# Edge loop of a graph-attention layer: pick matrices of 32 columns, fp32 expansion over 32 rows, GpSimd only gathers

**Profiler page.** How to read it: one execution, slowest core, us unless ns; L and a number is a source line. 1 busy time by engine, 2 the same in 40 slices (tenths; PEclk the granted TensorE clock), 3 DMA queues, 4 the chain that set the end, 5 groups by cost and what they waited for, 6 DMA issues and landing times. The chain is left out here.

```text
span 2900.8 us, 44997 instructions
## 1 busy us (share of the span) xinstructions
PE 2475.7 (85%) x9333; PEld 1524.7 (53%) x9333; DVE 2474.3 (85%) x4881; ACT 1535.6 (53%) x4794; POOL 1951.6 (67%) x2132
## 2 busy tenths in 40 slices
PE   4999997888988899898898898898999557877776
PEld 2888885444555555555555555555555334444443
DVE  7997775898998898899999998988988469898987
ACT  1222222666766677667667676676677013333333
POOL 2111112887888888888888888888886058888886
PEclk9999998899999999999999999999999579999998
DMA  5333333888888888888888888888886243333332
GB/s 144 126 135 125 132 129 133 296 281 272 283 279 277 279 277 282 277 283 280 282 276 283 283 283 280 276 287 283 285 270 215 75 114 124 128 110 128 114 124 81
DMA packets 221821, 623.12 MB, mean 215 GB/s; under 512 B 31048, under 2 KB 47605, under 8 KB 221693
## 3 DMA queue, kind: packets, MB, share of 16 engines
q0 software_dynamic: 138768, 484.59, 50.3%
q1 hardware_dynamic: 82925, 137.36, 13.9%
HBM read 549.16 MB, written 85.79 MB: 219 GB/s over the span
## 5 line engine op out<-in xcount | busy, mean ns | idle before, releaser
L940 POOL DMA_INDIRECT kv<-kv_rows,idx x840 | 945.0, 1125 | 218.3 <-issue 200.6
L1093 PE MATMUL bank<-wv,pick 128*128 128x512 f32 x1680 | 936.0, 643 | 2.6 <-POOL wv L948 2.6
L1003 ACT ACTIVATE wv<-kv,zm 128x64 f32<-128x64 f32 x3360 | 833.7, 336 | 10.9
L1129 DVE TENSOR_TENSOR prod<-kv,bank 128x512 f32<-128x512 f32 x840 | 570.2, 679 | 137.2 <-PE bank L1066 89.6
L1141 DVE TENSOR_REDUCE score<-prod 128x8 f32<-128x512 f32 x840 | 565.4, 673 | 22.8 <-issue 22.8
L1095 PEld LDWEIGHTS bank<-zm,pick 128*128 128x128 f32 x1680 | 334.9, 199 | 435.4 <-issue 435.4
L1064 PE MATMUL bank<-q_g,expand 128*128 128x512 f32 x840 | 420.6, 501 | 80.5 <-DVE q_g L1134 56.2
L982 ACT ACTIVATE away<-bank,minus_p 128x512 bf16<-128x512 f32 x210 | 142.8, 680 | 500.2 <-PE bank L1053 500.2
L948 POOL TENSOR_TENSOR wv<-kv,zm 128x512 f32<-128x512 f32 x315 | 338.5, 1075 | 18.7 <-ACT zm L1024 10.9
L1066 PE MATMUL bank<-q_g,expand 128*128 128x512 f32 x840 | 348.1, 414 | 0.0
L1093 PEld LDWEIGHTS bank<-wv,pick 128*128 128x128 f32 x1680 | 299.9, 199 | 83.6 <-issue 27.4
(11 more groups left out here) (222 smaller groups left out, 3800.4 us busy)
## 6 DMA issues: line engine op xcount, KB each, us to landing
parts<-part_sb SPq DMA_DIRECT2D x105, 264.0 KB, 5.4
kv_rows<-kv_out SPq DMA_DIRECT2D x49, 512.0 KB, 2.9
kv<-kv_rows,idx POOLq DMA_INDIRECT x840, 5.7
xt<-in_x_dram SPq DMA_DIRECT2D x49, 256.0 KB, 3.2
q_rows<-q_out SPq DMA_DIRECT2D x49, 256.0 KB, 2.0
x_one<-in_x_dram SPq DMA_DIRECT2D x49, 256.0 KB, 2.8
x_two<-in_x_dram SPq DMA_DIRECT2D x49, 256.0 KB, 3.8
out_dram<-o_sb SPq DMA_DIRECT2D x49, 256.0 KB, 2.1
```

The costliest lines, as they stand in the source:

```text
L940: g.indirect_dma_start(out=kv[a.slot][:, j, :], out_offset=None, in_=kv_rows[:, :], in_offset=bass.IndirectOffsetOnAxis(ap=idx[a.slot][:, ...
L1003: last = act.activation(wv[j][:, cols], kv[b.slot][:, j, DM + h * DK:DM + (h + 1) * DK], ACT.Copy, scale=zm[b.slot][:, j, h:h + 1])
L1093: pe.matmul(SUMS[b.half][:, :], pick[b.slot][:, j, :], wv[j][:, :], start=j == 0, stop=j == GT - 1).then_inc(sums_done, 1)
L1129: v.tensor_tensor(out=prod[(c.slot * GT + j) % 3][:, :], in0=kv[c.slot][:, j, 0:DM], in1=EXPANDED[j % 2][:, :], op=ALU.mult).then_inc(prod ...
```

**Old kernel.**

| | us |
|---|---|
| kernel, median of 3 runs | 2914.06 (2911.03 to 2916.51) |
| the profiled execution, span from first to last instruction | 2900.8 |
| TensorE matmul busy | 2475.7 (85%) |
| VectorE busy | 2474.3 (85%) |
| GpSimd busy | 1951.6 (67%) |
| ScalarE busy | 1535.6 (53%) |
| DMA queue of the gathers, packets as a share of 16 engines' span | 50.3% |

**Task.**

```python
q = (h @ Wq).reshape(n, H, DK); k = (h @ Wk).reshape(n, H, DK); v = (h @ Wv).reshape(n, H, DK)
e = jnp.einsum('ehd,ehd->eh', k[src], q[dst]) / np.sqrt(DK)
m = jax.ops.segment_max(e, dst, num_segments=n)
ex = jnp.exp(e - m[dst])
z = jax.ops.segment_sum(ex, dst, num_segments=n)
attn = ex / z[dst]
a = jax.ops.segment_sum(attn[:, :, None] * v[src], dst, num_segments=n)
x = _layernorm(h + a.reshape(n, DM) @ Wo, ln1_g, ln1_b)
f = jax.nn.relu(x @ W1 + b1) @ W2 + b2
return _layernorm(x + _layernorm(x + f, ln2_g, ln2_b))     # shortened: outer residual and norm
```

**Patch.** The pick matrix of a tile has 32 columns and not 128, and its product writes only the 32 partitions of the group's result in which the tile's runs (and its neighbour's) lie. The tiles of a group are taken in the order 0, 2, 4, 6, 1, 3, 5, 7. The expansion is one fp32 product over the 32 query rows of that window, in place of two fp32r products (high part and rest) over 128 rows; the expansion matrix comes from one comparison on VectorE, of a key row that the DMA broadcasts, in place of a spreading product on TensorE and two passes of ScalarE. GpSimd's three weighted tiles go to ScalarE (six tiles in all) and VectorE (two); ScalarE takes the copies of the indices too. ScalarE writes a second copy of the exponentials to PSUM, which VectorE reads.

```diff
-            ACT_TILES, POOL_TILES, DVE_TILES = (0, 2, 4, 6), (1, 3, 5), (7,)
+            ORDER = tuple(range(0, GT, 2)) + tuple(range(1, GT, 2))
+            DVE_TURNS, ACT_TURNS = (0, 1), (2, 3, 4, 5, 6, 7)
...
+            def window(j):
+                return slice(j // 2 * 2 * FEW, (j // 2 + 1) * 2 * FEW)
...
-                        sp.dma_start(key_row[a.slot][:, :], key_rows[ds(a.tiles(0), GT), :].rearrange(
-                            "t e -> (t e)").unsqueeze(0)).then_inc(key_in[a.slot], 16)
+                        sp.dma_start(key_b[a.slot][:, :], key_rows[ds(a.tiles(0), GT), :].rearrange(
+                            "(i h) e -> i (h e)", h=2).unsqueeze(1).to_broadcast([GT // 2, 2 * FEW, 2 * P])).then_inc(
+                                key_in[a.slot], 16)
...
                     def gather(a, n, top):
                         if a.past(NSLOT):
-                            g.wait_ge(sums_done, a.tiles(j + 1 - NSLOT * GT))
+                            past = a.s - (NSLOT - 1)
+                            if n == 0:
+                                g.wait_ge(prod_done, past * GT)
+                                g.wait_ge(wv_dve, past * ND)
+                            if n in ACT_TURNS and ACT_TURNS.index(n) % 2 == 0:
+                                g.wait_ge(wv_act, past * NA - NA + (ACT_TURNS.index(n) + 2))
...
                     def step(i, k, top):                                  # GpSimd
-                        plan = (0, 1, 2, 3, "w1", 4, "w3", 5, 6, "w5", 7)
+                            gather_queries(a, top)
+                            for n in range(GT):
+                                gather(a, n, top)
...
                     def step(i, k):                                       # ScalarE
                         if a.exists:
-                            make_expand(a, 0)
+                            copy_indices(a)
                         if b.exists:
+                            exps(b)
                             weigh(b, 0)
-                        if a.exists:
-                            make_expand(a, 1)
-                            split_queries(a)
...
                         if e.exists:
                             evacuate(e)
                         if b.exists:
-                            weigh(b, 2)
-                            weigh(b, 3)
+                            for m in range(1, NA):
+                                weigh(b, m)
...
-                        pe.matmul(EXPANDED[j % 2][:, :], expand[c.slot][h][:, m * P:(m + 1) * P], q_g[c.slot][:, 0:DM],
-                                  start=True, stop=False)
-                        pe.matmul(EXPANDED[j % 2][:, :], expand[c.slot][h][:, m * P:(m + 1) * P], q_g[c.slot][:, DM:2 * DM],
-                                  start=False, stop=True).then_inc(expanded, 1)
+                        pe.matmul(EXPANDED[n % 2][:, :], expand[c.slot][rows, cols], q_f[c.slot][rows, :],
+                                  start=True, stop=True).then_inc(expanded, 1)
...
-                        pe.matmul(SUMS[b.half][:, :], pick[b.slot][:, j, :], wv[j][:, :], start=j == 0,
-                                  stop=j == GT - 1).then_inc(sums_done, 1)
-                        pe.matmul(SMALL[b.half][:, 0:2 * H], pick[b.slot][:, j, :], zm[b.slot][:, j, :], start=j == 0,
-                                  stop=j == GT - 1).then_inc(zsum_done, 1)
+                            pe.wait_ge(wv_dve, b.s * ND + ND)
+                        else:
+                            pe.wait_ge(wv_act, b.s * NA + 2 * pair)
+                        for n in turns:
+                            j = ORDER[n]
+                            pe.matmul(SUMS[b.half][window(j), :], pick[b.slot][:, j, :], wv[n][:, :], start=j % 2 == 0,
+                                      stop=j % 2 == 1).then_inc(sums_done, 1)
+                        for n in turns:
+                            j = ORDER[n]
+                            pe.matmul(SMALL[b.half][window(j), 0:2 * H], pick[b.slot][:, j, :], zm[b.slot][:, j, :],
+                                      start=j % 2 == 0, stop=j % 2 == 1).then_inc(zsum_done, 1)
...
-                        plan = "x0 x1 T e3 x2 B x3 k0 e4 x4 e5 k1 x5 e6 x6 e7 x7 s0 s1 s2"
+                        plan = "x0 x1 T e2 x2 B x3 e3 x4 x5 x6 s0 x7 s1"
...
+                        v.tensor_scalar(out=expand[a.slot][:, :], in0=key_b[a.slot][:, :], scalar1=row_of_p[:, 0:1],
+                                        scalar2=None, op0=ALU.is_equal).then_inc(expand_ready, 1)
...
-                        plan = "p0 copy p1 scans r0 p2 r1 subtract p3 r2 p4 r3 picks p5 r4 p6 r5 weigh p7 r6 split r7"
+                        plan = "p0 copy p1 scans r0 p2 r1 subtract p3 r2 p4 picks r3 p5 w0 r4 p6 w1 r5 p7 r6 expand r7"
```

More of the change, by code:

```diff
@@ L821, in build @@
             q_f = three("q_f", [P, DM])
-            q_g = three("q_g", [P, 2 * DM], f32r)
-            key_row = three("key_row", [1, GT * P], bf16)
+            key_b = three("key_b", [P, 2 * P], bf16)
             idx = three("idx", [P, GT, 1], i32)
             q_idx = three("q_idx", [P, 1], i32)
-            away = [sb(f"away{h}", [P, GT // 2 * P], bf16, st) for h in range(2)]
-            expand = [[sb(f"expand{i}_{h}", [P, GT // 2 * P], f32r, st) for h in range(2)] for i in range(NSLOT)]
+            expand = three("expand", [P, 2 * P])
             prod = three("prod", [P, DM])
@@ L835, in build @@
             zm = three("zm", [P, GT, 2 * H])
-            pick = three("pick", [P, GT, P])
-            wv = [sb(f"wv{j}", [P, DM], f32, st) for j in range(GT)]
+            pick = three("pick", [P, GT, 2 * FEW])
+            wv = [sb(f"wv{n}", [P, DM], f32, st) for n in range(GT)]
             part_sb = three("part_sb", [P, W])
-            KEY, TURNS, EXPANDED, SUMS, SMALL = bank[0], bank[1], bank[2:4], bank[4:6], bank[6:8]
-            kv_in = [[sem(f"kv_in{i}_{j}") for j in range(GT)] for i in range(NSLOT)]
+            WEIGHT, TURNS, EXPANDED, SUMS, SMALL = bank[0], bank[1], bank[2:4], bank[4:6], bank[6:8]
+            kv_in = [[sem(f"kv_in{i}_{n}") for n in range(GT)] for i in range(NSLOT)]
             q_in, key_in, breaks_in, part_out = (
                 [sem(f"{n}{i}") for i in range(NSLOT)] for n in ("q_in", "key_in", "breaks_in", "part_out"))
-            q_high, q_split = sem("q_high"), sem("q_split")
             q_clear, idx_ready, issue = sem("q_clear"), sem("idx_ready"), sem("issue")
-            key_spread, away_ready, expand_ready, expanded = (
-                sem("key_spread"), sem("away_ready"), sem("expand_ready"), sem("expanded"))
+            expand_ready, expanded = sem("expand_ready"), sem("expanded")
             prod_done, score_done, score_turned = sem("prod_done"), sem("score_done"), sem("score_turned")
@@ L922, in gather_queries @@
                     def gather_queries(a, top):
[L923 to L928, removed]
                         g.wait_ge(idx_ready, a.s * 2 + 2)
                         g.sem_inc(issue, 1)
+                        if a.past(NSLOT):
+                            g.wait_ge(expanded, a.tiles(-(NSLOT - 1) * GT))
+                            g.sem_inc(issue, 1)
                         g.indirect_dma_start(out=q_f[a.slot][:, :], out_offset=None,
@@ L934, in gather_queries, with gather @@
                                              bounds_check=top, oob_is_err=False).then_inc(q_in[a.slot], 16)
-                    def gather(a, j, top):
+                    def gather(a, n, top):
                         if a.past(NSLOT):
-                            g.wait_ge(sums_done, a.tiles(j + 1 - NSLOT * GT))
[L939 to L950, removed]
+                            past = a.s - (NSLOT - 1)
@@ L952, in step @@
+                        g.indirect_dma_start(out=kv[a.slot][:, n, :], out_offset=None, in_=kv_rows[:, :],
+                                             in_offset=bass.IndirectOffsetOnAxis(ap=idx[a.slot][:, ORDER[n], 0:1], axis=0),
+                                             bounds_check=top, oob_is_err=False).then_inc(kv_in[a.slot][n], 16)
                     def step(i, k, top):
-                        a, b = Group(i, k, 1), Group(i, k, -1)
+                        a = Group(i, k, 1)
                         if a.exists:
@@ L970, in _ @@
                         gather_queries(first, top)
-                        for j in range(GT):
-                            gather(first, j, top)
+                        for n in range(GT):
+                            gather(first, n, top)
                         run_steps(g, lambda i, k: step(i, k, top))
@@ L989, in split_queries, with copy_indices @@
[L989 to L997, removed]
+                    def copy_indices(a):
+                        if a.past(NSLOT):
+                            act.wait_ge(prod_done, a.tiles(-(NSLOT - 1) * GT))
+                        act.activation(q_idx[a.slot][:, :], run_nodes[:, ds(a.s, 1)], ACT.Copy).then_inc(idx_ready, 1)
```

(125 more changed lines are left out.)

44 lines of the change are left out of this document (14 added, 30 removed).

**Effect.** Run time went up by 27.5%.

The changed kernel takes 3719.02 us (median of 4 runs, 3717.37 to 3719.94), the kernel before 2912.55 us beside it (2910.11 to 2916.51, 4 runs): a ratio of 1.275, 95% interval 1.267 to 1.282, 806 us more.

A forecast was written before the change was run, and what follows sets the result against it. The prediction took DMA, 14.4 us per group, as the highest floor, with TensorE the doubt. It expected 15.0 us per group in place of 16.5: 1.5 x 105 = 157 us less, 2757 us; range 2670 to 2850.

The forecast's parts named there:

- VectorE about 13 us per group, ScalarE 13.4: Per group, VectorE's products, reductions and smaller work take about 13 us; ScalarE's six weighted tiles and smaller work 13.4 us.
- The DMA's 14.4 us is the highest floor: Transferred rows, 13.9 us per group, plus about 0.5 us for the broadcast key load; highest if TensorE keeps away.
- Pairs of products may run side by side: On TensorE, a pair's sums in different column windows might overlap, as the Trainium skill says; no profile row showed it.
- TensorE needs near 12 us of a group with pairs side by side, near 16 without: TensorE's expansions and sums at 0.86 us per product: near 12 us with overlap; near 16 without, gain only 50 us.
- Half clock would mean 1.7 us per product and 18 us per group, about 3070 us: Strongest way to be slower: narrow products leave TensorE at half clock, 18 us per group, about 3070 us; slower 0.09.
- Turns and waits add about 1 us to TensorE's 14.9: Without overlap, TensorE's expansions and sums take 14.9 us per group; turns and waits bring that near 16.

**Why the prediction was wrong.**

The forecast was 2757 us, from 15.0 us per group of eight tiles; the kernel took 3719 us, from 24.6.

**The main cause: TensorE ran the whole edge loop at half clock, and the narrow products brought the clock down, above all the 32-row expansions.** The granted clock, as a part of full speed, was 0.94 in the loop before and 0.50 after, from 580 to 3100 us. Giving the expansions 128 rows and changing nothing else brought the clock to 0.87 and the kernel to 3185 us, 534 of the 806 us. The reverse, 32 rows in the kernel before and nothing else, lowered its clock to 0.81 and made it 7% slower (3105 us); there one group took 14.7 us at full clock and another, of the same work, 24.0 us at a clock of 0.57.

**The second cause: the order of TensorE's plan.** The first pair of sums stands ahead of the eighth expansion and needs a tile that VectorE weighs late; VectorE's last product needs that expansion. TensorE waited 1.78 us per group, then VectorE 3.50 us. The order also keeps the first two pairs of sums apart, which run side by side when they follow each other: 2.03 us for both, where one pair takes 1.92. With the expansion moved ahead of the pair, the kernel took 3282 us, 437 us less, at the same clock of 0.50; per group TensorE was busy 2.3 us less and idle 2.0 us less. With that move and 128-row expansions together it took 2846 us in its one run, 67 us less than the kernel before: with these two undone, the rest of the change seems to pay. That kernel's expansions add up the query rows of four tiles, so it is no finished kernel.

The steps of the prediction, one by one:

- *VectorE about 13 us per group, ScalarE 13.4.* Right within 0.5 us: 633.65 and 632.06 us in 48.9 groups are 13.0 and 12.9 us. The quarter-size pick fell from 1.37 to 0.42 us. A tile weighted on VectorE fell from 1.28 to 0.68 us on average; one took 0.68 us in the kernel before as well (at 1411.14 us), between two of GpSimd's weightings.
- *The DMA's 14.4 us is the highest floor.* It never came to bear: the DMA share fell from 0.84 to 0.55, which is 13.5 us of the 24.6. With both causes undone it was 0.83 of a group of 16.0 us, 13.3 us; so the 14.4 us were about 1 us too high.
- *Pairs of products may run side by side.* They do. Two 32-row expansions took 2.08 us and one alone 2.04; four 32-column sums took 2.03 us and two 1.92, all at half clock. The Trainium skill, "TensorEngine Tiling (Array Packing)", Key Properties, says that different tiles can load weights and multiply in parallel; the trace agrees by these numbers.
- *TensorE needs near 12 us of a group with pairs side by side, near 16 without.* This step failed. It took every product at 0.86 us, a time of full clock; measured, TensorE was busy 20.7 us per group (1010.94 us in 48.9 groups) at half clock. The clock's mean of 0.94 had been measured on products of 128 rows and 128 columns, and the step carried it over to products of another shape.
- *Half clock would mean 1.7 us per product and 18 us per group, about 3070 us.* The mechanism was named, as the strongest way to be slower, with a chance of 0.09 for slower; its size was far off: 24.6 us. The 18 us do not follow from the 1.7 us: sixteen such products, one after another, are 27 us, and with the sums of each pair side by side still 20 us. Measured: of the eight expansions two pairs took 2.19 and 2.08 us and the other four about 2.06 us each, 12.5 us; four pairs of sums with their small sums took 1.94 us each (from the first pair's start to the next expansion's), 7.8 us; that is 20.3 us of TensorE, and the turns and the idle time stand on top.
- *Turns and waits add about 1 us to TensorE's 14.9.* This missed too: TensorE stood idle 3.9 us per group. The plans were read as sums per engine, not as a chain. The chain of weighted tile, first pair of sums, eighth expansion and last product is written in the two plans of the diff and needed no trace of the chip to be seen.

Not shown: why wide expansions raised the clock further (0.87) than 128-column picks did (0.75). Nor is the narrow shape alone shown to be enough for a clock that never rises: in the kernel before, 32-row expansions and 32-column sums together left 0.71 and cost 165 us. The moved expansion, at 0.50 too, rules that one order out; the other differences (one fp32 product in place of two fp32r ones, pairs side by side) were not tried apart. Nor is it shown what share of the 534 us is the clock and what share is that wide expansions don't overlap; by argument alone the second works against the first, so that the clock itself costs more than the 534 us. An order that lets the 32-row form reach full clock wasn't tried.

**What to carry to other kernels.**

Here products packed side by side gave back at half clock what they saved: two narrow sums took 1.92 us at half clock, two wide ones 1.88 us at full clock. With such products, read the granted clock of the loop and not the busy share alone. Before a sum of busy times is trusted, walk the two plans that feed each other: a step that waits for a late product of another engine must not stand ahead of one that this engine needs next. A change of several parts is judged by undoing them in pairs: here either cause, left in alone, kept the kernel slower than before (3185 and 3282 us), and with both undone it took 2846 us.

**What the runs showed of the hardware.**

- The granted clock stayed at its lower level from 580 to 3100 us with TensorE 84% busy, and through 1200 us of the loop at 91% too (with the eighth expansion moved ahead), and rose to 0.87 at 77% busy with 128-row expansions. In this case a busy TensorE was no sign of a full clock.
- At every sixth group, where the loop turns back, VectorE stood still for about 9 us in the changed kernel, waiting for nothing that the profile shows; in 1200 us these were 71.3 us in 8 waits, against 23.9 us in the kernel before:

```profile
DVE prod L1107 <- issue: 71.3, 8, 10.1
```

  That is some 1.5 us of a group's 24.6. Its cause was not tried.
